# A new order of calls on every engine, with the table-loading gelu moved forward

**Profiler page.** One profiled execution on the slowest core, in us unless ns is written; L12 is line 12 of the kernel. 1 busy time (PEld: TensorE's weight loads), 2 busy tenths in 40 slices (PEclk: granted clock), 3 DMA queues, 4 the chain that ended last, 5 costly groups with the idle time before them and its releaser, 6 DMA issues.

```text
span 135.6 us, 6089 instructions; the slowest of 8 cores (134.3 to 135.6 us)
## 1 busy us (share of the span) xinstructions
PE 117.7 (87%) x2774; PEld 80.6 (59%) x2774; DVE 73.6 (54%) x155; ACT 67.0 (49%) x128; POOL 39.1 (29%) x68
## 2 busy tenths in 40 slices
PE   0099998999998999899998798868899999999990
PEld 0067675353465558688887576743755357885770
DVE  0332125879889887842523565585754753443252
ACT  4101264698965585345344341368456766533700
POOL 8103040624463410000000404003168000599430
PEclk9999999999999999999999999999999999999999
DMA  4880000500031000000000000000000000000004
GB/s 97 170 269 29 0 5 0 176 0 0 0 93 74 2 7 5 0 5 5 5 5 5 5 5 0 5 5 0 5 0 5 0 0 5 7 0 5 5 5 155
DMA packets 2090, 3.94 MB, mean 29 GB/s; under 512 B 144, under 2 KB 1168, under 8 KB 2064
## 3 DMA queue, kind: packets, MB, share of 16 engines
q1 hardware_dynamic: 2064, 3.55, 9.1%
HBM read 3.02 MB, written 0.52 MB: 26 GB/s over the span
## 4 chain that ended last, share of the span: by engine, by line
PE 74%; DVE 9%; ACT 7%; DMA 4%; issue 2%; POOL 1%; SPq 0%; DVEq 0%; ACTq 0%
PE psum L748 11%; PE psum L430 10%; PE psum L735 10%; PE psum L387 8%; PE psum L595 5%; DMA late<-in_x 4%; PE psum L611 3%; PE psum L462 3%; PE psum L558 2%; PE psum L439 2%; PE psum L776 2%; PE psum L762 2%; PE psum L671 1%; PE psum L472 1%; PE psum L658 1%
## 5 line engine op out<-in xcount | busy, mean ns | idle before, releaser
L332 POOL TENSOR_TENSOR st<-st,minus_half 128x8 f32<-128x8 f32 x6 | 10.3, 1712 | 53.2 <-DVE st L1245 53.2
L349 POOL TENSOR_TENSOR kT<-kT,early 128x512 f32<-128x512 f32 x12 | 15.1, 1274 | 18.2 <-DVE early L1425 18.0
L1101 ACT ACTIVATE early<-psum,rest 128x512 f32<-128x512 f32 x24 | 15.3, 691 | 3.8 <-PE psum L735 3.8
L735 PE MATMUL psum<-staged_hats,w_up 64*64 64x512 f32 x128 | 16.8, 606 | 0.1
L1425 DVE TENSOR_TENSOR early<-psum,conv_sum_gate 128x512 f32<-128x512 f32 x14 | 9.7, 690 | 10.9 <-PE psum L748 9.6
L748 PEld LDWEIGHTS psum<-rest,early 128*64 128x64 f32 x384 | 12.1, 138 | 5.7 <-issue 4.0
L748 PE MATMUL psum<-rest,early 128*64 128x64 f32 x384 | 13.3, 224 | 0.2 <-DVE kT L1425 0.2
L430 PE MATMUL psum<-late,w_step 128*64 128x248 f32 x32 | 5.6, 497 | 6.5 <-DMA late<-in_x 6.5
L1339 DVE TENSOR_TENSOR gate_rows<-psum,rest 128x512 f32<-128x512 f32 x10 | 6.9, 689 | 3.6 <-PE psum L595 3.6
L1076 ACT COPY aT_XT<-psum 128x512 f32<-128x512 f32 x8 | 4.7, 587 | 6.8 <-PE psum L387 6.8
L430 PEld LDWEIGHTS psum<-late,w_step 128*64 128x64 f32 x32 | 3.1, 178 | 7.8 <-issue 6.4
(11 more groups left out here) (210 smaller groups left out, 270.8 us busy)
## 6 DMA issues: line engine op xcount, KB each, us to landing
front<-in_front SPq DMA_DIRECT2D x1, 577.5 KB, 8.7
rest<-in_rest SPq DMA_DIRECT2D x1, 568.0 KB, 4.0
late<-in_x SPq DMA_DIRECT2D x2, 256.0 KB, 5.8
late<-in_x SPq DMA_DIRECT2D x1, 512.0 KB, 7.9
w_up<-in_up SPq DMA_DIRECT2D x1, 512.0 KB, 3.7
out<-sq_y SPq DMA_DIRECT2D x2, 256.0 KB, 2.3
first<-in_first SPq DMA_DIRECT2D x1, 268.0 KB, 2.9
```

What stands on the lines that cost most here:

```text
L332: nc.gpsimd.tensor_tensor(Q[q].st[:, 1, :], Q[q].st[:, 0, :], minus_half[:], ALU.pow).then_inc(S[q]["norm_rstd"], 1)
L349: nc.gpsimd.tensor_tensor(t.acc[:], t.acc[:], t.product[:, e % 2, :], ALU.add).then_inc(S[q]["added"], 1)
L735: last = mm(bank(q, k)[dup[b], :], w_up[dup[a], e, b * HALF:(b + 1) * HALF], Q[q].xnT[dup[a], :], start=True, stop=True)
L1101: activation(Q[q].hid[e % HID_SLOTS][a], bank(q, UP_BANKS[n % len(UP_BANKS)]), ACT.Gelu, bias=b_up[:, e:e + 1]).then_inc(S[q]["act_done"], 1)
```

**Starting point.**

| what | value |
|---|---|
| time, median of 2 | 137.75 us (137.56 to 137.94) |
| profiled execution, its own time | 137.38 us |
| its span on the slowest core (core 5) | 135.6 us |
| spans of the 8 cores | 134.3 to 135.6 us |
| granted TensorE clock | 1.000 on seven cores, 0.996 on core 4 |
| TensorE (PE) busy | 117.7 us, 87% of the span |
| VectorE (DVE) busy | 73.6 us, 54% |
| ScalarE (ACT) busy | 67.0 us, 49% |
| GpSimd (POOL) busy | 39.1 us, 29% |
| TensorE's share of the chain that ended last | 74% |

**Reference program.**

```python
def _L0_tok_ref(...):        # windows of 8 steps, filtered, projected to 64, relu
    out = jnp.einsum('blfd,fd,fdk->blk', windows, filt, W)
    return jax.nn.relu(out + b_k)
def step(S, inp):            # attention: a scan over 248 tokens, state 64 x 64
    sa = jnp.einsum('bvk,bk->bv', S, -kk_t)
    S = S * dec_t[:, None, :] + sa[:, :, None] * b_t[:, None, :] + v_t[:, :, None] * k_t[:, None, :]
    o_t = jnp.einsum('bvk,bk->bv', S, r_t)
...
    # after the scan: norm of o, bonus, gate g, W_o
    top_vals, top_idx = jax.lax.top_k(logits, K)      # ffn: 2 of 8 experts
    for e in range(E):
        h = jax.nn.gelu(jnp.einsum('bsd,dh->bsh', xn, W1[e]) + b1[e], approximate=False)
        y = y + (jnp.einsum('bsh,hd->bsd', h, W2[e]) + b2[e]) * w_full[..., e, None]
h = _L0_tok_ref(x, ...)
h = h + _L0_attn_ref(_layernorm(h), ...)
h = h + _L0_ffn_ref(_layernorm(h), ...)
```

**Patch.** The lists of calls on GpSimd, TensorE, ScalarE and VectorE are put in another order. The set of calls stays the same but for one detail: `seat_gelu(0)`, a gelu over one element per partition, stands behind `move_z(0, 2)` and no longer ahead of `gelu(1, 15)`, so the table load moves there too. The functions themselves are unchanged. On GpSimd the additions of the experts' results are also reordered, and on VectorE some of the last steps, which are left out here.

```diff
--- before.py
+++ after.py
@@ -354,12 +354,12 @@
             zero_padding(0)
             zero_padding(1)
             build_bases(0)
+            build_bases(1)
             rsqrt(0, "ln1")
             rsqrt(1, "ln1")
             inverse_norms(0)
             bonus_keys(0)
             inverse_norms(1)
-            build_bases(1)
             bonus_keys(1)
             rsqrt(0, "gn")
             rsqrt(0, "ln2")
...
@@ -781,29 +781,29 @@
             pe.wait_ge(zeroed, 1)
             pe.wait_ge(first_loaded, 16)
             conv(0, 2, range(0, 3))
-            conv(0, 2, range(3, 5))
             conv(0, 0, range(0, 2))
             conv(0, 0, range(2, 4))
+            conv(0, 2, range(3, 5))
             conv(0, 1, range(0, 2))
             conv(0, 1, range(2, 4))
             conv(1, 2, range(0, 3))
+            late_weights(0)
+            centre_h(0)
             conv(1, 0, range(0, 2))
-            centre_h(0)
-            late_weights(0)
+            conv(1, 2, range(3, 5))
             conv(1, 0, range(2, 4))
-            conv(1, 2, range(3, 5))
             conv(1, 1, range(0, 2))
             conv(1, 1, range(2, 4))
             turn_x1(0)
+            keep_warm(1, 1, FILL)
             keep_warm(1, 1, FILL)
             centre_h(1)
             project_early(0)
             keep_warm(1, 1, FILL)
             project_late(0)
             project_r(0)
-            keep_warm(1, 1, FILL)
+            turn_x1(1)
             norms(0)
-            turn_x1(1)
             project_v(0)
             project_early(1)
             project_g(0)
@@ -822,52 +822,52 @@
             level_y(0, 0)
             x_first(0)
             turn_inverse_norms(1)
+            project_g2(1)
             level_z(0, 0)
-            project_g2(1)
+            project_vb(1)
             level_y(0, 1)
+            hat(0, 0)
             level_t(0, 0)
-            hat(0, 0)
-            project_vb(1)
+            bonus_rows(1)
             level_z(0, 1)
-            bonus_rows(1)
+            scores(1, 0)
             level_y(0, 2)
             hat(0, 1)
             level_t(0, 1)
-            scores(1, 0)
+            scores_n(1)
             level_z(0, 2)
             scores(1, 1)
             level_y(0, 3)
             level_t(0, 2)
+            level_y(1, 0)
             level_z(0, 3)
-            scores_n(1)
+            x_first(1)
             level_y(0, 4)
             level_t(0, 3)
-            x_first(1)
-            level_y(1, 0)
+            level_z(1, 0)
+            chunk_r(0, 0)
             level_z(0, 4)
-            chunk_r(0, 0)
-            level_z(1, 0)
+            level_y(1, 1)
+            level_t(1, 0)
+            hat(1, 0)
             chunk_sa(0, 0)
-            hat(1, 0)
             chunk_state(0, 0)
             chunk_o(0, 0)
-            level_y(1, 1)
+            level_z(1, 1)
             chunk_r(0, 1)
-            level_t(1, 0)
             chunk_sa(0, 1)
+            level_t(1, 1)
             chunk_state(0, 1)
-            level_z(1, 1)
             chunk_o(0, 1)
             chunk_r(0, 2)
             level_y(1, 2)
             chunk_sa(0, 2)
-            level_t(1, 1)
             hat(1, 1)
             chunk_state(0, 2)
             chunk_o(0, 2)
             chunk_r(0, 3)
+            level_z(1, 2)
             chunk_sa(0, 3)
-            level_z(1, 2)
             chunk_o(0, 3)
             level_y(1, 3)
             level_t(1, 2)
@@ -876,8 +876,8 @@
             level_y(1, 4)
             level_t(1, 3)
             head_norm(0)
+            level_z(1, 4)
             chunk_r(1, 0)
-            level_z(1, 4)
             out_proj(0)
             chunk_sa(1, 0)
             chunk_state(1, 0)
@@ -891,45 +891,45 @@
             chunk_sa(1, 2)
             chunk_state(1, 2)
             router(0)
+            up(0, 0)
             chunk_o(1, 2)
             chunk_r(1, 3)
-            up(0, 0)
+            up(0, 1)
+            chunk_sa(1, 3)
             residual_rows(1)
-            chunk_sa(1, 3)
             chunk_o(1, 3)
-            up(0, 1)
             gates(0)
             up(0, 2)
             down(0, 0)
             head_norm(1)
             down(0, 1)
+            up(0, 3)
             out_proj(1)
-            up(0, 3)
             down(0, 2)
             up(0, 4)
             down(0, 3)
+            up(0, 5)
             turn_xn(1)
-            up(0, 5)
+            down(0, 4)
             router(1)
             up(1, 0)
             up(0, 6)
             up(1, 1)
-            down(0, 4)
+            down(0, 5)
+            up(1, 2)
             up(0, 7)
-            up(1, 2)
             gates(1)
-            down(0, 5)
+            down(0, 6)
             down(1, 0)
             up(1, 3)
             down(1, 1)
-            down(0, 6)
-            down(1, 2)
             gated_biases(0, 0)
             up(1, 4)
+            down(1, 2)
+            down(0, 7)
             down(1, 3)
-            down(0, 7)
+            up(1, 5)
             down(1, 4)
-            up(1, 5)
             gated_biases(0, 1)
             gather(0, 0)
             up(1, 6)
@@ -1122,49 +1122,50 @@
             projected_w2(0)
             square_k(0)
             decay_sum(0)
+            move_x1(1)
             projected_k(0)
-            move_x1(1)
             projected_r(0)
             projected_v(0)
-            rise(0)
+            decay(0)
             projected_w1(1)
-            decay(0)
+            projected_a(1)
             projected_g(0, 0)
             projected_g(0, 1)
-            projected_a(1)
+            rise(0)
+            projected_w2(1)
             square_k(1)
-            projected_w2(1)
+            projected_k(1)
+            projected_vb(0)
+            key_factor(1)
+            move_g(0)
             decay_sum(1)
-            key_factor(1)
-            projected_vb(0)
-            move_g(0)
             projected_r(1)
             projected_v(1)
-            projected_k(1)
             projected_g(1, 0)
+            projected_g(1, 1)
             move_first(0)
-            projected_g(1, 1)
+            decay(1)
             move_z(0, 0)
             rise(1)
-            decay(1)
+            projected_vb(1)
+            move_hat(0, 0)
             move_t(0, 0)
-            move_hat(0, 0)
-            projected_vb(1)
+            move_g(1)
             move_z(0, 1)
-            move_g(1)
             move_hat(0, 1)
             move_t(0, 1)
             move_z(0, 2)
+            seat_gelu(0)
             move_t(0, 2)
             move_z(0, 3)
+            move_first(1)
             move_t(0, 3)
-            move_first(1)
+            move_z(1, 0)
+            move_r(0, 0)
             move_z(0, 4)
-            move_r(0, 0)
-            move_z(1, 0)
             move_hat(1, 0)
+            move_t(1, 0)
             move_r(0, 1)
-            move_t(1, 0)
             move_z(1, 1)
             move_r(0, 2)
             move_t(1, 1)
@@ -1175,44 +1176,44 @@
             move_t(1, 2)
             move_z(1, 3)
             move_t(1, 3)
+            move_z(1, 4)
             move_r(1, 0)
-            move_z(1, 4)
             square(0, "ln2", ((1 + LN_EPS) / D) ** 0.5)
             move_r(1, 1)
             move_r(1, 2)
             ffn_affine(0)
+            gelu(0, 0)
+            gelu(0, 1)
             move_r(1, 3)
-            gelu(0, 0)
+            gelu(0, 2)
             gate_tanh(0)
             square(1, "gn", D ** -0.5)
-            gelu(0, 1)
-            gelu(0, 2)
             move_gates(0)
             gelu(0, 3)
             gelu(0, 4)
             gelu(0, 5)
+            gelu(0, 6)
             square(1, "ln2", ((1 + LN_EPS) / D) ** 0.5)
-            gelu(0, 6)
             gelu(0, 7)
             gelu(0, 8)
             gelu(0, 9)
             ffn_affine(1)
             gelu(0, 10)
+            gelu(0, 11)
             gelu(1, 0)
             gelu(1, 1)
-            gelu(0, 11)
+            gelu(1, 2)
             gelu(0, 12)
-            gelu(1, 2)
             gate_tanh(1)
             gelu(1, 3)
             gelu(0, 13)
+            gelu(0, 14)
             move_gates(1)
+            gelu(0, 15)
             gelu(1, 4)
             gelu(1, 5)
             gelu(1, 6)
             gelu(1, 7)
-            gelu(0, 14)
-            gelu(0, 15)
             gelu(1, 8)
             gelu(1, 9)
             gelu(1, 10)
@@ -1220,7 +1221,6 @@
             gelu(1, 12)
             gelu(1, 13)
             gelu(1, 14)
-            seat_gelu(0)
             gelu(1, 15)
 
         @block.vector
@@ -1447,61 +1447,61 @@
             variance(1, "ln1")
             mix(0, M_K)
             mix(0, M_R)
+            normalise(1, "ln1")
             mix(0, M_G)
-            normalise(1, "ln1")
             mix(0, M_V)
             key_norms(0)
             decay_scan(0)
             token_steps(1)
+            new_keys(0)
             mix(1, M_K)
+            spread_inverse_norms(0)
             mix(1, M_R)
+            reading_down(0)
             mix(1, M_G)
```

(49 more changed lines are left out.)

**Predicted.** TensorE, busy without a pause from 100 us, was taken to set the end, so only its earlier idle time could be won. Gains of 0.3 + 0.4 + 0.5 = 1.2 us off 137.75 gave 136.5 us, 8 in 10 between 135.1 and 138.1.

**After the run.** The kernel now needs 2.9% more time.

The changed kernel took 142.10 us (median of 11 runs, 140.96 to 143.17), the kernel before 138.04 us (10 runs, 137.31 to 138.74). The ratio is 1.0289, with a 95% interval of 1.0249 to 1.0328: slower by 2.9%. It is worked out from the fast runs alone, without the changed kernel's slow one of 143.17 us. The prediction had said 136.5 us.

The account below looks back on a forecast made before the run.

Parts of the forecast that it names:

- The second step: Second quad's transpose moved ahead of the norms: the copy after it can come 0.8 us sooner, 0.4 us should survive.
- The third step: Second quad's inversion levels started a slot earlier, other quad's work between: idle time of 40 to 90 us shrinks about 0.5 us.
- The first step: Gelu table load moved from before the first expert's gelu to behind the copy ending at 54.94 us: 0.3 us gained.
- The danger that was named: First quad's chunk steps, LayerNorm and router end later; idle time in 90 to 100 us grows about 1.5 us: 139.2 us.

**Why the prediction was wrong.**

The prediction said 136.5 us, 1.2 us faster; measured was slower by 2.9% (142.1 against 138.0 us).

**The main cause was left out of it.** The prediction said that the change acts in three places. The order of the very first convolution calls was not among them: it stood in the sum at nothing, without a reason, and it is the larger part of the loss. The new order puts the convolution of the sum of both halves of x ahead of the last two taps of the even half, and so takes away work of 1.2 to 1.7 us (by core, in the kernel before) that covered the late arrival of the odd half. Moved alone in the old kernel, this pair of calls made it 1.73% slower (1.25 to 2.21%); put back alone in the changed kernel, it brought the ratio from 1.0289 to 1.0116. On the slowest core of the changed kernel TensorE paused 1.68 us, then ran 16 matmuls in 3.58 us that took 2.08 to 2.65 us on the cores without a pause. In the kernel with that move alone, fill matmuls in the pause, which are pure extra work, lowered the ratio from 1.0173 to 1.0089 (0.54 to 1.23% slower). They cannot shorten the wait, so by these two ratios about half of the cost was the slow array and not the wait itself.

**The slowest of eight.** On the core whose profile stood ahead of the prediction, the sum was ready at 9.0 us, about when three taps are done; with that core's times the move costs nearly nothing. But other cores began the sum anywhere between 6.1 and 9.0 us, and their TensorE began between 5.3 and 6.5 us. Before, this did not matter: on every core 13.8 to 14.9 us passed from the first matmul to the first transpose. Now it was 14.2 to 17.7 us, and the time is that of the worst core. One core's page could not show this; the timelines of the others could. The old order has its limit too: with it, but with the rest of the changed kernel and the second quad's decay scan put ahead of its new keys, one core began the sum only at 10.09 us, paused 1.52 us and needed 16.0 us. Its array had just come to the short spacing before the pause, and kept it:

```profile
8.66 0.74 PE L430 MATMUL psum<-late,first 128*64 128x248 f32 x4
10.93 1.89 PE L430 MATMUL psum<-late,first 128*64 128x248 f32 x16 [1.52 <-DVE late L1240]
```

**What every core lost, by stage.** TensorE's timelines, lowest and highest core, in us from the first matmul of one stage to that of the next:

| stage | before | changed |
|---|---|---|
| first transpose to first scores | 17.7 | 18.2 |
| first scores to first `level_z` | 6.8 | 8.6 |
| first `level_z` to router | 41.3 to 42.1 | 40.9 to 41.0 |
| router to the end of the last gather | 45.1 | 44.9 |

The three terms of the prediction can be held against these stages.

**The second step, the earlier transpose (0.4 us gain): right in what it saw, wrong in what survived.** The transpose did follow its input at once. But this stage became 0.5 us longer. In it `new_keys(0)` now precedes the spread of the inverse norms on VectorE. It releases a GpSimd multiplication, beside which the spread takes 1.49 us instead of 0.42, and TensorE waits 0.88 us for the keys behind it. With all calls ahead of the inversion levels in the old order, the first scores were back at 17.7 us and the stretch from the first transpose to the last gather was 0.6 us shorter. That the spread alone is to blame for these 0.6 us was not isolated.

**The third step, the inversion levels a slot earlier (0.5 us gain): the failed term among the three.** From the first scores to the router it should have gained 0.5 us; this came out 0.7 to 1.5 us longer. The prediction looked at TensorE's list and did not cost VectorE's. There the first mask of the first quad now stands behind the second quad's new keys and decay scan; it runs 3.7 us after the step ahead of it, against 1.6 before. Part of this is the scan itself, 2.30 us instead of 1.22, as it runs beside the GpSimd multiplication that the new keys have just released. With the scan put ahead of the new keys, and the convolution in its old order, it took 1.22 us again, the first `level_z` came 0.74 us earlier, and the stretch from the first transpose to the last gather fell from 112.66 to 111.89 us. What remains of the delay of the first `level_z`, 1.1 us, comes with the other calls that were moved ahead of it; which of them is not shown. In the old kernel the new order of this stretch alone cost 1.0% (0.7 to 1.4%). The Trainium skill (GPSIMD Engine Reference, Key points) says that GpSimd shares its interfaces to the on-chip memory with VectorE and contends with VectorE instructions that read two inputs from there or run in a two-port mode. The trace agrees for the scan, which reads two such inputs; the spread, with one, and 0.42 us where two-input calls on the same tile size take 0.67, would be the other case, which no run here tests apart from its time beside the multiplication.

**What the new order gave back.** From the first `level_z` to the router it was 0.4 to 1.2 us shorter. Part of this is a late start being made up: the old list with only the stretch of the first levels in the new order, and so the same late mask, took 41.1 to 41.9 us there. Without the two losses above, 112.66 less 0.6 and less 0.77 is 111.3 us, within the 110.9 to 111.7 us of the old kernel. By this sum (the two edits were not run together) all the rest of the new order neither gains nor loses more than its cores scatter. It does not follow that any part can be put back: the stretch of the first levels in its old order, in the otherwise new list with the old convolution, brought `level_z` forward but raised the ratio from 1.0116 to 1.0176, because a call behind it then waited 1.48 us for a mask.

**The first step, the table load (0.3 us gain): right in kind, and nearly in size.** Load and seat took 1.5 us in the gap behind the copy. VectorE's wait for the tanh fell from 0.47 to 0.21 us; the gates, which the prediction expected no earlier than before, came 5.8 us after the router's first matmul instead of 6.0, and from the router to the last gather 0.2 us were gained. The load was not moved alone in any run, so its share in these 0.2 us is not shown. The Trainium skill (ScalarE: Activation LUTs, What ACT_TABLE_LOAD costs) puts a load at 1283 ns and a drain of about 1380 ns on top; the trace has the 1.28 us and shows no such drain here, as the load starts 0.01 us after the copy ends and the seat 0.02 us after the load.

**The danger that was named** (the first quad's chunk steps ending later, 139.2 us) is not what happened: the router did come 1.1 to 2.0 us later after the first transpose, but this delay arose ahead of the chunk steps, and the idle time of 90 to 100 us did not grow. It named neither the start nor the collisions, and 4% for slower by over 2% was far too little for a diff that moves calls on four engines nearly from end to end.

**What to carry to other kernels.**

Where a list of calls waits for transfers, compare all cores and not one: the slack that a call has is its slack on the core with the latest data, and the slowest core sets the time. An early pause of TensorE can cost twice, as the array may stay at its lower rate for longer; work that does not depend on the late data belongs there. When calls are reordered, cost every engine's list, and look at what each moved call releases on GpSimd and what VectorE does in that very microsecond.

**What was not expected of the hardware.**

A VectorE scan of 512 elements took 1.22 us alone or when it started 0.23 us ahead of a GpSimd multiplication, and 2.30 us when it started 0.10 us behind it; the spread of one value per group took 0.42 us alone and 1.49 us beside the same multiplication. The one that starts second pays: GpSimd took 1.32 us when first and 2.06 us behind the scan, though its spans in the profile are rough. And the half rate of TensorE after a pause of 1.7 us at the start lasted for 4.1 us of matmuls (9.83 to 13.92 us), while the column of the granted clock read 1.00 throughout; on the one core that had a pause of 1.5 us once its array was at the short spacing, the 16 matmuls behind it took 1.89 us.
